# Quartered product with merged attention weights, and columns loaded instead of transposed

**Profiler page.** One profiled execution on the slowest core, in us unless ns is written; L12 is line 12 of the kernel. 1 busy time (PEld: TensorE's weight loads), 2 busy tenths in 40 slices (PEclk: granted clock), 3 DMA queues, 4 the chain that ended last, 5 costly groups with the idle time before them and its releaser, 6 DMA issues. The chain is left out here.

```text
span 4085.9 us, 83454 instructions
## 1 busy us (share of the span) xinstructions
PE 4018.7 (98%) x29372; PEld 3018.0 (74%) x29372; DVE 3040.6 (74%) x6476; ACT 2298.7 (56%) x5934; POOL 1455.9 (36%) x1744
## 2 busy tenths in 40 slices
PE   7999999999999999999999999999999999999998
PEld 5777787877767777777777777777777777777775
DVE  5555545555478888778888887888888888887885
ACT  1222222222267766766667666666666666676664
POOL 2222222222124333333433333334444444444445
PEclk8999999999999999999999999999999999999999
DMA  4001010000344344434333445454444445444434
GB/s 142 28 28 33 20 31 22 28 28 17 127 115 105 100 104 115 104 101 109 97 100 101 107 121 140 110 143 113 122 112 122 110 119 130 121 126 129 117 106 100
DMA packets 794817, 389.04 MB, mean 95 GB/s; under 512 B 466464, under 2 KB 721952, under 8 KB 794400
## 3 DMA queue, kind: packets, MB, share of 16 engines
q1 hardware_dynamic: 758304, 328.47, 30.4%
q10 hardware_dynamic: 36096, 55.24, 4.8%
HBM read 230.91 MB, written 152.60 MB: 94 GB/s over the span
## 5 line engine op out<-in xcount | busy, mean ns | idle before, releaser
L1094 PE MATMUL bank<-xtile,wt 128*128 128x259 f32 x4096 | 1070.1, 390 | 6.3 <-PEq L659 2.5
L1094 PEld LDWEIGHTS bank<-xtile,wt 128*128 128x128 f32 x4096 | 735.0, 190 | 148.4 <-issue 59.4
L1486 ACT ACTIVATE xyinv<-bank 128x512 f16<-128x512 f32 x768 | 451.6, 589 | 317.7 <-PE bank L1429 313.9
L1743 PE MATMUL bank<-wot,xnt 128*128 128x512 f32 x1024 | 537.5, 611 | 1.3 <-DVE xnt L1702 0.8
L1098 PE MATMUL bank<-wt,xtile 128*128 128x512 f32 x1024 | 520.3, 606 | 0.0
L1462 DVE TENSOR_TENSOR wlev<-bank,mask 128x256 f16<-128x256 f32 x768 | 317.1, 414 | 149.7 <-PE bank L1429 146.0
L446 PE MATMUL bank<-hb,wt 128*128 128x128 f32 x2816 | 375.5, 277 | 8.4 <-DVE part L486 5.7
L1124 DVE SCALAR_TENSOR_TENSOR vraw<-bank,taps,vraw 128x256 f32<-128x256 f32 x768 | 363.5, 476 | 26.7 <-ACT vraw L1117 13.1
L446 PEld LDWEIGHTS bank<-hb,wt 128*128 128x128 f32 x2816 | 349.5, 193 | 30.5 <-issue 21.5
L1429 PEld LDWEIGHTS bank<-xyinv,lth 128*128 128x128 f16 x3584 | 202.1, 98 | 143.2 <-issue 70.8
L523 PE MATMUL bank<-wd_sb,hid 128*128 128x512 f32 x704 | 304.8, 592 | 0.0
(11 more groups left out here) (189 smaller groups left out, 8484.6 us busy)
## 6 DMA issues: line engine op xcount, KB each, us to landing
v_scratch<-vraw SPq DMA_DIRECT2D x64, 512.0 KB, 3.2
vtok<-v_scratch SPq DMA_DIRECT2D x512, 64.0 KB, 2.1
x_scratch<-tq SPq DMA_DIRECT2D x508, 64.0 KB, 1.8
xnt<-x_scratch SPq DMA_DIRECT2D x508, 64.0 KB, 2.4
grows<-row_scratch ACTq DMA_DIRECT2D x126, 256.0 KB, 3.7
k_scratch<-kraw SPq DMA_DIRECT2D x32, 512.0 KB, 2.6
ktok<-k_scratch SPq DMA_DIRECT2D x256, 64.0 KB, 2.4
b_scratch<-kraw SPq DMA_DIRECT2D x256, 64.0 KB, 1.8
```

Of the source, the lines that this page charges most:

```text
L1094: j = pe.matmul(b_p[:, 0:WIN], wt[:, k, c:c + P], xtile[:, par, k, :], **st)
L1486: act.activation(dst, b_inv[p][:].rearrange("p (a h b s) -> p a h b s", a=2, h=HEADS, s=z), ACT.Copy).then_inc(s[f"xy_sb{p}"], 1)
L1743: i = pe.matmul(b_o[:], xnt[:, h], wot[:, h], start=(h == 0), stop=(h == GV - 1))
```

**Timings so far.**

- median of 3 runs: 4095.62 us (4094.95 to 4097.18)
- profiled execution, own time: 4087.71 us
- its span: 4085.9 us
- PE busy: 4018.7 us, 98%
- VectorE (DVE) busy: 3040.6 us, 74%
- ScalarE (ACT) busy: 2298.7 us, 56%
- GpSimd (POOL) busy: 1455.9 us, 36%

**Task.**

```python
x = layernorm(hidden)                                   # 4 x 1024 tokens, 512 features
def ffn(x):
    routed = sigmoid(x @ w_router + b_router) > 0.5
    h1 = rmsnorm(x, norm1_w)
    h = x + (h1 @ wv + bv) @ wo                         # the product that the change touches
    h2 = rmsnorm(h, norm2_w)
    mlp = (silu(h2 @ w_gate) * (h2 @ w_up)) @ w_down    # inner width 1408
    return where(routed, h + mlp, x)
out = hidden + attention(x) * silu(ffn(x))              # gated linear attention, 16 heads
```

**Modification.** For all units but the first, the columns `xt` are not made by transposes: they are loaded from a second, transposed layout of the input in DRAM (`x_cols`), and VectorE subtracts the mean and multiplies by the scale of each token. These two lines of numbers are written to DRAM from `mv` and `rstd` and read back, spread over all partitions. The product with `wvo` becomes 7 products of quarters (2 row blocks of 128 each, 256 output columns), with sums of weights that VectorE makes once (`wsums`), sums of columns once per unit (`xsums`), and 8 additions into `h` in place of 2. The order lists change accordingly.

```diff
+        def dve_columns(dve, u):
+
+            dve.wait_ge(s["xt_in"], 16 * u)
+            dve.wait_ge(s["st_in"], 16 * u)
+            raw = xt[:, u % 2]
+            mean, scale = (lines[:, i].unsqueeze(1).broadcast_to([P, KT, FTILE]) for i in range(2))
+            dve.tensor_tensor(raw, raw, mean, ALU.subtract).then_inc(s["xtd"], 1)
+            dve.wait_ge(s["xtd"], NJ * u + 1)
+            dve.tensor_tensor(raw, raw, scale, ALU.mult).then_inc(s["xtd"], 1)
+
...
+        def dve_weight_sums(dve):
+
+            dve.wait_ge(s["a_ps"], NJ)
+            dve.wait_ge(s["cb_ps"], 1)
+            dve.tensor_tensor(o3, o22, o12, ALU.subtract).then_inc(s["at_sum"], 1)
+            dve.wait_ge(s["at_sum"], 3)
+            dve.tensor_tensor(o1, o12, o11, ALU.subtract).then_inc(s["at_sum"], 1)
+            dve.wait_ge(s["at_sum"], 4)
+            dve.tensor_tensor(o2, o22, o1, ALU.subtract).then_inc(s["at_sum"], 1)
+            dve.wait_ge(s["at_sum"], 5)
+            dve.tensor_tensor(n3[:], o21, o2, ALU.subtract).then_inc(s["at_sum"], 1)
+
+        def sides(u):
+
+            t = xt[:, u % 2]
+            return t[:, 0:KH, 0:P], t[:, KH:KT, 0:P], t[:, 0:KH, P:2 * P], t[:, KH:KT, P:2 * P]
+
+        def dve_row_sums(dve, u):
+
+            x11, x12, x21, x22 = sides(u)
+            dve.wait_ge(s["xtd"], NJ * (u + 1))
+            dve.wait_ge(s["a_ps"], NJ * u)
+            dve.tensor_tensor(x1, x21, x22, ALU.add).then_inc(s["at_sum"], 1)
+            dve.tensor_tensor(x3, x11, x21, ALU.subtract).then_inc(s["at_sum"], 1)
+            dve.wait_ge(s["at_sum"], 4 * u + 3)
+            dve.tensor_tensor(x2, x1, x11, ALU.subtract).then_inc(s["at_sum"], 1)
+            dve.wait_ge(s["at_sum"], 4 * u + 5)
+            dve.tensor_tensor(x4, x12, x2, ALU.subtract).then_inc(s["at_sum"], 1)
+
+        def square(pe, dst, rows, w, first):
+
+            for k in range(KH):
+                i = pe.matmul(dst, rows[:, k], w[:, k], start=first and k == 0, stop=k == KH - 1, skip_group_check=True)
+            return i
+
+        def pe_attn_four(pe, u):
+
+            x11, x12, x21, x22 = sides(u)
+            pe.wait_ge(s["xtd"], NJ * (u + 1))
+            if u == 1:
+                pe.wait_ge(s["at_sum"], 6)
+            pe.wait_ge(s["h_sb"], added(u))
+            if u >= 2:
+                pe.wait_ge(s["selw"], NJ * (u - 1))
+            square(pe, bank[6][:, 0:D // 2], x11, o11, True)
+            square(pe, bank[6][:, D // 2:], x12, o21, False)
+            pe.wait_ge(s["at_sum"], 4 * u + 4)
+            square(pe, bank[7][:, 0:D // 2], x1, o1, True)
+            square(pe, bank[7][:, D // 2:], x3, o3, False).then_inc(s["a_ps"], 1)
+
+        def pe_attn_three(pe, u):
+
+            x11, x12, x21, x22 = sides(u)
+            pe.wait_ge(s["at_sum"], 4 * u + 6)
+            pe.wait_ge(s["h_sb"], added(u) + 4)
+            square(pe, bank[6][:, 0:D // 2], x2, o2, False)
+            square(pe, bank[7][:, 0:D // 2], x4, o22, False)
+            square(pe, bank[7][:, D // 2:], x22, n3, False).then_inc(s["a_ps"], 1)
+
+        def dve_attn_four(dve, u):
+
+            at, lo, hi = added(u), slice(0, D // 2), slice(D // 2, D)
+            dve.wait_ge(s["rst"], 4 * u + 4)
+            dve.wait_ge(s["xc"], NJ * (u + 1))
+            dve.wait_ge(s["a_ps"], NJ * u + 1)
+            top, low = h[:, u % 2, 0, lo], h[:, u % 2, 1, hi]
+            dve.scalar_tensor_tensor(out=top, in0=bank[6][:, lo], scalar=r1[:, 0:1], in1=top, op0=ALU.mult, op1=ALU.add).then_inc(s["h_sb"], 1)
+            dve.scalar_tensor_tensor(out=low, in0=bank[7][:, lo], scalar=r1[:, 1:2], in1=low, op0=ALU.mult, op1=ALU.add).then_inc(s["h_sb"], 1)
+            dve.wait_ge(s["h_sb"], at + 1)
+            dve.scalar_tensor_tensor(out=top, in0=bank[6][:, hi], scalar=r1[:, 0:1], in1=top, op0=ALU.mult, op1=ALU.add).then_inc(s["h_sb"], 1)
+            dve.wait_ge(s["h_sb"], at + 2)
+            dve.scalar_tensor_tensor(out=low, in0=bank[7][:, hi], scalar=r1[:, 1:2], in1=low, op0=ALU.mult, op1=ALU.add).then_inc(s["h_sb"], 1)
+
+        def dve_attn_three(dve, u):
+
+            at, lo, hi = added(u) + 4, slice(0, D // 2), slice(D // 2, D)
+            dve.wait_ge(s["a_ps"], NJ * (u + 1))
+            dve.wait_ge(s["h_sb"], at)
+            top, low, both_low = h[:, u % 2, 0, hi], h[:, u % 2, 1, lo], h[:, u % 2, 1, :].rearrange("p (a c) -> p a c", a=2)
+            dve.scalar_tensor_tensor(out=top, in0=bank[6][:, lo], scalar=r1[:, 0:1], in1=top, op0=ALU.mult, op1=ALU.add).then_inc(s["h_sb"], 1)
+            dve.scalar_tensor_tensor(out=both_low, in0=bank[6][:, lo].unsqueeze(1).broadcast_to([P, 2, D // 2]), scalar=r1[:, 1:2], in1=both_low, op0=ALU.mult, op1=ALU.add).then_inc(s["h_sb"], 1)
+            dve.wait_ge(s["h_sb"], at + 1)
+            dve.scalar_tensor_tensor(out=top, in0=bank[7][:, lo], scalar=r1[:, 0:1], in1=top, op0=ALU.mult, op1=ALU.add).then_inc(s["h_sb"], 1)
+            dve.wait_ge(s["h_sb"], at + 2)
+            dve.scalar_tensor_tensor(out=low, in0=bank[7][:, hi], scalar=r1[:, 1:2], in1=low, op0=ALU.mult, op1=ALU.add).then_inc(s["h_sb"], 1)
 
...
-        front = ["gate", "gate", ("cum",), "gate", ("rates",), ("columns", 0), "gate", ("columns", 1), "gate", ("attn", 0), "gate", ("scale", 0), ("ba",), ("attn", 1), "gate",
-                 ("scale", 1), ("soft", 0), "gate", ("back", 0), "gate", ("back", 1), ("tokens",), "gate", "gate"]
-        first = ["gate", "gate", "gate", ("combine", 2), ("others", 2), ("stats",), ("normalise",), ("soft", 1), "gate", ("router",), "gate", ("soft", 2), "gate", ("soft", 3), "gate",
-                 ("cum",), ("columns", 0), "gate", ("rates",), ("columns", 1), ("attn", 0), "gate", ("scale", 0), ("ba",), ("attn", 1), "gate", ("scale", 1), ("soft", 0), "gate",
+        plain = [("columns", 0), ("columns", 1), ("attn", 0), ("squares", 0), ("scale", 0), ("ba",), ("attn", 1), ("squares", 1), ("scale", 1), ("soft", 0), ("back", 0), ("back", 1), ("tokens",)]
+        front = ["gate", "gate", ("cum",), "gate", ("rates",), ("xhat",), ("columns", 0), "gate", ("columns", 1), ("xsums",), "gate", ("four",), "gate", ("ba",), ("three",), ("squares", 0), ("squares", 1), "gate",
+                 ("scale", 0), ("scale", 1), ("soft", 0), "gate", ("back", 0), "gate", ("back", 1), ("tokens",), "gate", "gate"]
+        first = ["gate", "gate", "gate", ("combine", 2), ("others", 2), ("stats",), ("normalise",), ("soft", 1), "gate", ("router",), "gate", ("soft", 2), "gate", ("soft", 3), ("wsums",), "gate",
+                 ("cum",), ("xhat",), ("columns", 0), "gate", ("rates",), ("columns", 1), ("xsums",), "gate", ("four",), ("ba",), ("three",), ("squares", 0), ("squares", 1), "gate", ("scale", 0), ("scale", 1), ("soft", 0), "gate",
                  ("back", 0), ("back", 1), ("tokens",)]
...
+                def columns_in(u):
+                    if u >= 2:
+                        sp.wait_ge(s["a_ps"], NJ * (u - 1))
+                        sp.wait_ge(s["ba_ps"], u - 1)
+                        sp.wait_ge(s["xt_out"], 16 * (u - 1))
+                    sp.dma_start(xt[:, u % 2], x_cols[:, u * FTILE:(u + 1) * FTILE].rearrange("(k p) t -> p k t", p=P)).then_inc(s["xt_in"], 16)
+
+                def lines_through(u):
+                    sp.wait_ge(s["mvs"], NJ * (u + 1))
+                    sp.wait_ge(s["rst"], 4 * u + 2)
+                    if u == 1:
+                        sp.wait_ge(s["z_out"], 16 * len(zeros))
+                    else:
+                        sp.wait_ge(s["st_in"], 16 * (u - 1))
+                        sp.wait_ge(s["xtd"], NJ * u)
+                    for j in range(NJ):
+                        for i, part_of in enumerate((mv[:, j, 0:1], rstd[:, j:j + 1])):
+                            sp.dma_start(stat_d[i, j * P:(j + 1) * P].rearrange("(p a) -> p a", a=1), part_of).then_inc(s["st_out"], 16)
+                    sp.wait_ge(s["st_out"], 32 * NJ * u)
+                    sp.dma_start(lines, stat_d.rearrange("a t -> (a t)").partition_broadcast(P).rearrange("p (a t) -> p a t", a=2)).then_inc(s["st_in"], 16)
 
...
+                columns_in(1)
+                lines_through(1)
...
                         load(u + 1)
+                        columns_in(u + 1)
...
+                    if u + 1 < UNITS_F:
+                        lines_through(u + 1)
...
-                    if kind == "columns":
+                    if kind == "columns" and u == 0:
                         act_columns(act, u, *i)
...
-                    if kind == "columns":
+                    if kind == "columns" and u == 0:
                         pe_columns(pe, u, *i)
...
+    stat_d = nc.dram_tensor("stat_scratch", (2, FTILE), F32, kind="Internal").ap()
...
-    give("x", np.asarray(inputs["L0_attn_hidden_states"]).reshape(BATCH * T, D))
+    rows = np.asarray(inputs["L0_attn_hidden_states"]).reshape(BATCH * T, D)
+    give("x", rows)
+    give("x_cols", rows.T)
```

(76 more changed lines are left out.)

31 lines of the change are left out of this document (17 added, 14 removed).

**Estimate beforehand.** PE, busy for all 340.00 us of a mid-stage stretch, was taken to bound the feed-forward stage. From 4095.6 us, 26 saved and 3 kept back for waits gave 4072.6; predicted 4072 us, range 4065 to 4086.

**Outcome.** New time over old: 0.9957, so close to no change.

| | before | after |
|---|---|---|
| median of 6 runs, first chip | 4096.24 us (4091.7 to 4097.28) | 4078.61 us (4069.85 to 4079.87) |
| ratio | | 0.9957, 95% interval 0.9947 to 0.9967 |
| profiled execution: own time, span | 4087.71, 4085.9 us | 4069.85, 4068.1 us |
| PE busy | 4018.7 us, 98% | 3999.3 us, 98% |
| VectorE busy | 3040.6 us | 3147.1 us |

The changed kernel is 17.6 us faster. Executions of one kernel differ by several microseconds: the six of the changed kernel ran from 4069.85 to 4079.87 us, and the profiled one is the quickest of them. The profiled execution of the kernel before (4087.71 us) was quicker than all six of its timed ones here.

The account below looks back on a forecast made before the run.

Parts of the forecast that it names:

- PE sets the pace of the feed-forward stage: Feed-forward stage, 16 units: PE busy for all 340.00 us mid-stage, VectorE 181 us, so PE time removed counts, less new waits.
- The product saves 0.86 us and the transposes 0.88 us in each of 15 units: PE, feed-forward stage: product 6.88 to 6.02 us, 8 transposes removed; 1.74 us a unit, 26 us in 15 units.
- 3 us are lost to short waits: PE: 3 us kept back for waits before the transposes back and in unit 1, where weight sums are added.
- VectorE gets 6 us more a unit: VectorE, each unit: passes 2.4 us, four sums 1.7, additions 2 more; it idles almost half the time and should catch up.
- the statistics' way through DRAM: Statistics go through DRAM while the down products run for 19 us, which hides a few us of latency.
- The rival: Longer chain after the last three products holds PE at transposes back over 2 us a unit; about 4105 us; slower 0.08.
- the one left unsaid: Attention stage: unstated assumption that its length stays, so the first stage's whole gain reaches the end; no size given.

**Why the prediction was right, and which term was missing.**

The forecast was 4072 us (4065 to 4086), faster with 0.85; measured were 4078.6 us, 17.6 us faster, and on a second chip a ratio of 0.9942.

- *PE sets the pace of the feed-forward stage, so PE time taken out is time won.* Right. PE was busy for all 340 us of the mid-stage stretch before and after, and each turn became shorter by just what was taken out.
- *The product saves 0.86 us and the transposes 0.88 us in each of 15 units, 26 us.* Right: with only the products changed a turn took 63.78 us and with only the columns 63.73, against 64.60 (0.82 and 0.87 us less), with both 62.90 (1.70 less). The attention stage began 26.4 us earlier. The main cause of the faster kernel is this: 8 transposes and the difference between 16 passes of 512 columns and 28 of 256, gone from an engine without idle time. The pitch of 256 columns was read as 0.215 us and was 0.219. In the whole time the two halves are not worth the same: with the loaded columns alone the kernel was 16.6 us faster, with the products alone 1.9 us (ratio 0.9997, 0.9987 to 1.0006), since its first turns grew. What the products add to the columns in the whole time was not measured on one chip.
- *3 us are lost to short waits, before the transposes back and in unit 1.* The added waits were smaller: in the turn of unit 1, 2.75 us before a transpose back instead of 1.93, and a new one of 0.50; no wait in any later unit. And that turn also won 2.7 us, a wait ahead of the first transposes that went with them and that the forecast had not counted. So the first stage gained 26.4 us, not 23.
- *VectorE gets 6 us more a unit and catches up between the gates; the statistics' way through DRAM is hidden.* VectorE did catch up, 24% busier in mid-stage (225 us of 340 for 181). That is 7 us more a turn: the four sums of columns took 3.2 us and not 1.7, two of them beside GpSimd. The way through DRAM took 14.8 us in one turn, from 178.8 to 193.6 us, and not a few; the down products ended at 186.9 us, and VectorE used the numbers at 196.75 us, so it was hidden with 3 us to spare.
- *The rival: the longer chain of additions, squares and scaling holds PE at the transposes back for over 2 us in each unit.* It did not; PE waits nowhere in the first stage from the second turn on.
- *The step that failed is the one left unsaid: that the untouched attention stage keeps its length, so that all that the first stage wins arrives at the end.* It took 3006.7 us instead of 2998.2 in the first pair of traces and 3002.5 instead of 2998.1 in the second. By the medians 8.8 us of the gain are missing in the first pair and 2.8 in the second, the latter not clear of zero. The first is why 17.6 us came of 26.4. That the number came out as near as it did is in part luck: the first stage gained 3.4 us more than forecast, which made up for some of the loss in the other.

What took it back was narrowed down by runs, and stays open. Not the added transfers and DRAM tensors: with the loaded columns and the old product the stage took 2999.0 us. Not the earlier start: with 25.8 us of useless products put back into the changed kernel the stage started as before, and the kernel was 4.2 us slower (0.8 to 7.8) than the kernel before. With the products alone the stage began 7.0 us earlier, but the kernel was only 1.9 us faster, so 5.1 us are missing (1.7 to 9.5 by the interval); with the loaded columns alone nothing is missing by the medians (between 3.5 us more than expected and 6.7 less). So, as far as the intervals can tell, the loss goes with the seven products: their added work, the position that the program's instructions take with them, or both. One kernel's executions spread widely: eleven of the unchanged one ran from 4087.84 to 4100.55 us on one chip, with a granted clock of 0.996 in the quickest and 0.993 in the slowest. A stage length from one trace carries this spread.

The position does move waits. PE's stream has 59991 records before and is fetched by 234 packets of 16 KB, 256 records each. (The count of packets follows the stream: 233 for the 59736 records with the loaded columns alone, 236 for the 60366 with the products alone.) The change puts 105 more ahead of the attention stage. The old kernel with nothing but 26 small products (104 records) in front has long waits at the same instructions as the changed kernel: at one place 1.31 us (1.74 in the changed kernel, 0.22 before), at another 2.00 (2.14, and 0.61 before). That it costs time in the sum is not shown. In the one trace the stage took 3003.5 us, but by the medians that kernel was 13.5 us slower, of which 12.2 are its longer start. The changed kernel with 37 small products in front (148 records, so nearly back at the old position) lost the first of those waits and had others, so this position does not give the sum. How the fetch would delay the work is not shown either: at the place that was looked at, what came late was a transfer from DRAM to ScalarE. The clock took a part in the first pair: 17 us of the stage at the lower level against 6.8, after waits of 2.1 to 3.7 us of PE, by estimate about 5 us. In the second pair it was 9.8 against 6.8, and with the useless products put back 6.5, so the clock does not explain the loss by itself.

The Trainium skill, page "Runtime: NRT & Kernel Launch", section "Instruction fetch mechanics", says that each engine's instructions are refilled in 16 KiB blocks of 256 instructions through a DMA queue of its own, and that the cost of crossing a boundary is mostly hidden. The trace agrees on the size (234 packets of 16 KB). On the cost nothing here contradicts it: shifting PE's stream by 104 records moved single waits by 1.1 to 1.4 us, but the 1.3 us left in the medians is not clear of zero.

**What to carry to other kernels.**

Where one engine is busy without a gap, the pitch of its instructions, read from two rows of different length, gave the time saved in each turn to within 3% (1.74 us forecast, 1.70 measured), even though another engine got 24% more to do. But in a kernel with a long stage behind the changed one, look at the length of that untouched stage before explaining a shortfall, and take it from the medians of many executions as well as from a trace: here a traced execution was up to 8 us from its kernel's median (4087.71 against 4095.62 us). A gain under 0.2% should not be read from one layout of the program or from one execution.

**What the runs showed of the hardware.**

- The position of PE's instruction stream, in pieces of 256 records, moved single waits in a stage whose code is the same: 0.22 us before, 1.74 us in both traces of the changed kernel (105 records more, two chips), 1.31 us in the old kernel with 104 records put in front, 0.20 us in the changed kernel with 148 more.
- Executions of one kernel on one chip differed by up to 12.7 us (4087.84 to 4100.55), with a mean granted clock of 0.996 at the quick end and 0.993 at the slow end.
- VectorE and GpSimd slowed each other down where VectorE read two operands from SBUF. Changed kernel, timeline of DVE, then of POOL:

```profile
512.52 1.63 DVE L362 TENSOR_TENSOR xt<-xt,f_zero 128x1024 f32<-128x1024 f32 x1
...
515.52 0.42 DVE L404 TENSOR_TENSOR grows<-xt 128x256 f32<-128x256 f32 x1
...
517.17 1.37 DVE L409 TENSOR_TENSOR grows<-xt,grows 128x256 f32<-128x256 f32 x1
```

```profile
513.03 2.26 POOL L284 TENSOR_TENSOR h<-xn,cbias 128x512 f32<-128x512 f32 x1
...
516.82 1.45 POOL L284 TENSOR_TENSOR h<-xn,cbias 128x512 f32<-128x512 f32 x1
```

A sum of 256 columns takes 0.42 us alone and 1.37 us beside GpSimd's addition. It is not the operands: with the products alone, the same last sum came after GpSimd's addition and took 0.42 us. GpSimd's addition of 512 columns took 1.27 us in the kernel before and 1.85 us in the mean after, up to 2.26. The Trainium skill, page "GPSIMD Engine Reference", section "Specifications", names this: the SBUF interfaces are shared with VectorE, with contention for VectorE instructions with two SBUF inputs. The trace agrees. It cost nothing in the first stage, where neither engine sets the pace: PE had no idle time in mid-stage.
- A store of 128 single numbers from 128 partitions took 7.1 to 8.6 us from issue to landing, in the median, and the lines spread over all partitions (256 KB) 4.7 us. The last part of the down products and the gates behind them hid these.
